# Straight code for experts and feed-forward, single gathers and scatters in turn, butterflies for the folded weights

### What is the reference?

```python
# feed-forward, INTER = 1024; fwht is the normalized Walsh-Hadamard transform, x is layer-normed
x = fwht(x * SU_ug) / SCALE
x_up, x_gate = x @ W_up.T * (Wscale_ug[:INTER] * SCALE), x @ W_gate.T * (Wscale_ug[INTER:] * SCALE)
x = fwht(silu(x_gate) * x_up * SU_dp) / SCALE
x = x @ W_down.T * (Wscale_dp * SCALE)

# experts, E = 64, top 8 of 64, capacity 128 tokens for each expert, inner width 96
xe = zeros((E, 128, 256)).at[flat_e, pos].set(x_rep, mode='drop')
g, u = split(einsum('ech,ehf->ecf', xe, gate_up_proj), 2)
ye = einsum('eci,eih->ech', silu(g) * u, down_proj)
y = sum over the 8 choices of topw * ye[flat_e, pos]
```

### What was edited?

The fold loads the two weight matrices on one queue and the scales on another; VectorE does the transform across 128-row blocks by additions and subtractions (three stages for the down weights, one for gate and up), so that TensorE does one product for each 512 columns. The feed-forward layer is unrolled over its chunks, takes the layer norm chunk by chunk, splits the low parts between VectorE and GpSimd, and its first products wait for four pieces. The experts are unrolled; GpSimd gathers one expert and scatters the one five before it in turn, with no operation between, indexes directly from the index table, and the sums are read back in four pairs of transfers, each added when it has landed.

```diff
+        STAGES = 3
+
+        jobs = [(w_dn[:, 2 * n:2 * n + 2, :].rearrange("p c n -> p (c n)"), [(c, D) for c in (2 * n, 2 * n + 1)]) for n in range(KI // 2)] + \
+               [(w_ug[:, a1, 512 * c:512 * c + 512], (a1, c)) for c in range(QU) for a1 in range(KD)]
...
+            sp.dma_start(raw_dn[0][:], wdn_dram.rearrange("(k p) n -> p k n", p=P)).then_inc(dn_in, 16)
+            sp.dma_start(raw_ug[:], wug_dram.rearrange("(k p) n -> p k n", p=P)).then_inc(ug_in, 16)
...
+            pe.wait_ge(had_in, START + 16)
+            for n, (dst, of) in enumerate(jobs):
+                if n < KI // 2:
+                    pe.wait_ge(dn_ready, START + 2)
+                else:
+                    pe.wait_ge(ug_ready, START + 2 * (of[1] + 1))
...
+                if n < KI // 2:
+                    moving = raw_dn[STAGES % 2][:, 2 * n:2 * n + 2, :].rearrange("p c n -> p (c n)")
+                    nc.tensor.matmul(ps[n % 4][:], had[:, 2, :], moving, start=True, stop=True).then_inc(folded, 1)
+                else:
+                    a1, c = of
+                    nc.tensor.matmul(ps[n % 4][:], had[:, 0, :], sum_ug[:, a1, 512 * c:512 * c + 512], start=True, stop=True).then_inc(folded, 1)
...
+            v.wait_ge(dn_in, START + 16)
+            for stage in range(STAGES):
+                span = 1 << stage
+                lower, upper = (raw_dn[stage % 2][:].rearrange("p (g two s) n -> p g two (s n)", two=2, s=span)[:, :, i, :] for i in range(2))
+                plus, minus = (raw_dn[(stage + 1) % 2][:].rearrange("p (g two s) n -> p g two (s n)", two=2, s=span)[:, :, i, :] for i in range(2))
+                for to, op in ((plus, ALU.add), (minus, ALU.subtract)):
+                    ins = nc.vector.tensor_tensor(to, lower, upper, op)
+                    if stage == STAGES - 1:
+                        ins.then_inc(dn_ready, 1)
+                    else:
+                        step.done(ins)
+                if stage < STAGES - 1:
+                    step.wait()
+            v.wait_ge(ug_in, START + 16)
+            for c in range(QU):
+                at = slice(512 * c, 512 * c + 512)
+                nc.vector.tensor_tensor(sum_ug[:, 0, at], raw_ug[:, 0, at], raw_ug[:, 1, at], ALU.add).then_inc(ug_ready, 1)
+                nc.vector.tensor_tensor(sum_ug[:, 1, at], raw_ug[:, 0, at], raw_ug[:, 1, at], ALU.subtract).then_inc(ug_ready, 1)
+                if c == 0:
+                    v.wait_ge(scales_in, START + 64)
+                scale(c)
+            for n in range(KI // 2, len(jobs)):
...
-        PIECES = [(w_ug[:, k, c:c + 512], ug[0][:, k, c:c + 512], ug[1][:, k, c:c + 512]) for c in range(0, 2 * INTER, 512) for k in range(KD)] + \
+
+        PIECES = [(w_ug[:, k, c:c + 512], ug[0][:, k, c:c + 512], ug[1][:, k, c:c + 512])
+                  for q in range(2) for c in (512 * q, INTER + 512 * q) for k in range(KD)] + \
                  [(w_dn[:, j:j + 2, :], dn[0][:, j:j + 2, :], dn[1][:, j:j + 2, :]) for j in range(0, KI, 2)]
+
+        def wait_pieces(engine, n):
+            engine.wait_ge(w_lo_v, START + n // 2)
+            engine.wait_ge(w_lo_p, START + n // 2)
...
+                if c == 0 and j % 4 == 0:
+                    wait_pieces(pe, 4 * (j // 4 + 1))
+                if c == 0 and t == 0:
+                    wait_pieces(pe, len(PIECES))
...
-                pool.wait_ge(w_hi, START + n + 1)
-                nc.gpsimd.tensor_tensor(lo, w, hi.bitcast(F32), ALU.subtract).then_inc(w_lo, 1)
-            with pool.Fori(0, NC) as c:
+                if n % 2 == 1:
+                    pool.wait_ge(w_hi, START + n + 1)
+                    nc.gpsimd.tensor_tensor(lo, w, hi.bitcast(F32), ALU.subtract).then_inc(w_lo_p, 1)
...
+            high(0, 4)
+            root(0)
+            to_features(0)
+            high(4, len(PIECES))
...
+                    if j == 2 and c + 1 < NC:
+                        root(c + 1)
...
-            layer_norm_statistics(nc, v, x_res, stats, mv, rstd, dve, var_ready, std_ready)
...
+            statistics(0)
+            low(0, 4)
+            normalize(0)
+            features_lo(0)
+            low(4, len(PIECES))
...
-                if not last:
+                    if c + 1 < NC and j == 1:
+                        statistics(c + 1)
+                    if c + 1 < NC and j == 3:
+                        normalize(c + 1)
...
-    STEP, G, R = 16, 4, 8
+
+    R, LAG = 8, 5
...
             for par in range(2):
-                sp.wait_ge(added[par], 16 * (E // 2))
-                sp.dma_start((x_res, odd)[par][:], sums_dram[par][0:T, :].rearrange("(t p) d -> p t d", p=P)).then_inc(back[par], 16)
+                wait_added(sp, E - 2 + par)
+            for i in range(BACK):
+                for par in range(2):
+                    sp.dma_start((x_res, odd)[par][:, BT * i:BT * i + BT, :],
+                                 sums_dram[par][P * BT * i:P * BT * (i + 1), :].rearrange("(t p) d -> p t d", p=P)).then_inc(back[i], 16)
...
-                pool.wait_ge(hT_psum, count(e + G - R))
-                pool.wait_ge(weight_ready, count(e + G - R))
-                carry_on_pool(nc, waits_p, 1 + m // G, carried, before(i))
-                for n in range(m, m + G):
-                    nc.gpsimd.indirect_dma_start(rows[n % R][:], None, rows_dram, bass.IndirectOffsetOnAxis(slot[n][:, 0:1], 0))\
-                      .then_inc(gathered[n % R], 16)
-
...
-                n = (m - G) % STEP
-                pool.wait_ge(y_ready, count(e - G + 1))
-                wait_added(pool, i, m, G + 2)
-                carry_on_pool(nc, waits_p, 1 + STEP // G + m, carried, carried_before)
-                nc.gpsimd.indirect_dma_start(sums_dram[n % 2], bass.IndirectOffsetOnAxis(slot[n][:, 0:1], 0), y[n % R][:], None,
-                                             bounds_check=T + P - 1, oob_is_err=True, compute_op=ALU.add).then_inc(added[n % 2], 16)
...
-            def tail():
-                for m in range(G):
-                    scatter(E // STEP, E + m, m, PER * (E // STEP) - G)
...
+            def gather(e):
+                if e >= R:
+
+                    pool.wait_ge(hT_psum, START + e - R + 1)
+                    pool.wait_ge(y_ready, START + e - R + 1)
+                nc.gpsimd.indirect_dma_start(rows[e % R][:], None, rows_dram, bass.IndirectOffsetOnAxis(slot_token[:, e:e + 1], 0))\
+                  .then_inc(gathered[e % R], 16)
+
+            def scatter(e):
+                pool.wait_ge(y_ready, START + e + 1)
+                if e >= 2:
+                    wait_added(pool, e - 2)
+                nc.gpsimd.indirect_dma_start(sums_dram[e % 2], bass.IndirectOffsetOnAxis(slot_token[:, e:e + 1], 0), y[e % R][:], None,
+                                             bounds_check=T + P - 1, oob_is_err=True, compute_op=ALU.add).then_inc(added[e % 2], 16)
+
+            for e in range(E + LAG):
+                if e < E:
+                    gather(e)
+                if e >= LAG:
+                    scatter(e - LAG)
...
+                if e >= 1:
+                    weigh(e - 1)
+            for i in range(BACK):
+                v.wait_ge(back[i], START + 32)
+                mine = x_res[:, BT * i:BT * i + BT, :]
+                nc.vector.tensor_tensor(mine, mine, odd[:, BT * i:BT * i + BT, :], ALU.add).then_inc(summed, 1)
```

More of the change, by code:

```diff
@@ L743, in mlp_weights @@
         raw_ug = sb("raw_ug", [P, KD, 2 * INTER], F32)
-        raw_dn = sb("raw_dn", [P, KI, D], F32)
+        sum_ug = sb("sum_ug", [P, KD, 2 * INTER], F32)
+        raw_dn = [sb(f"raw_dn{i}", [P, KI, D], F32) for i in range(2)]
         had = sb("had", [P, 4, P], F32)
@@ L749, in mlp_weights @@
         sc_d = sb("sc_d", [P, D], F32)
-        ps = [pb(f"ps{i}", [P, 512], F32) for i in range(2)]
-        landed, folded, scaled = sem("landed"), sem("folded"), sem("scaled")
+        ps = [pb(f"ps{i}", [P, 512], F32) for i in range(4)]
+        dn_in, ug_in, had_in, scales_in = sem("dn_in"), sem("ug_in"), sem("had_in"), sem("scales_in")
+        dve, dn_ready, ug_ready = sem("dve"), sem("dn_ready"), sem("ug_ready")
+        folded, scaled = sem("folded"), sem("scaled")
         block = start()
-        NLOAD = 7
@@ L786, in _, with scale @@
         @block.vector
         def _(v):
-            v.wait_ge(landed, START + 16 * NLOAD)
-            for n, (dst, sign, scale, _) in enumerate(jobs):
+            step = Steps(v, dve)
+            step.begin(0)
+            def scale(n):
+                dst, of = jobs[n]
                 v.wait_ge(folded, START + n + 1)
-                nc.vector.scalar_tensor_tensor(dst, ps[n % 2][:, 0:dst.shape[-1]], sign, scale, ALU.mult, ALU.mult)\
-                  .then_inc(scaled, 1)
+                if n < KI // 2:
+                    for i, (c, w) in enumerate(of):
+                        ins = nc.vector.scalar_tensor_tensor(w_dn[:, c, :], ps[n % 4][:, w * i:w * i + w], su_d[:, c:c + 1], sc_d[:], ALU.mult, ALU.mult)
+                else:
+                    a1, c = of
```

(177 more changed lines are left out.)

174 lines of the change are left out of this document (70 added, 104 removed).

### What did one profiled run look like?

The page is one execution under the profiler, slowest core; times in us unless marked ns, Lnnn a source line. Parts: engine busy times, 40 slices in busy tenths (PEclk is TensorE's granted clock), DMA queues, the critical chain, the costliest instruction groups (busy, mean ns, idle before and its releaser), DMA issues. The chain is left out here.

```text
span 4199.9 us, 60170 instructions
## 1 busy us (share of the span) xinstructions
PE 3325.2 (79%) x20508; PEld 2123.8 (51%) x20508; DVE 2177.5 (52%) x4985; ACT 1691.8 (40%) x3538; POOL 1273.0 (30%) x1468
## 2 busy tenths in 40 slices
PE   5888889789969898989987989998255389994452
PEld 2344435368844444537873444455145357764342
DVE  2766667332256676753226766674722344547321
ACT  1444546423325555663323555565011155541110
POOL 5324241122222222123231221214177200003573
PEclk9899999989979999999997999998577599995676
DMA  4222122100033223200003322313277300003676
GB/s 125 53 58 53 40 62 47 45 1 0 0 73 71 46 66 66 45 14 0 0 13 74 76 58 51 75 34 101 81 158 152 107 1 1 1 17 122 146 157 177
DMA packets 249288, 258.77 MB, mean 62 GB/s; under 512 B 34768, under 2 KB 224336, under 8 KB 248656
## 3 DMA queue, kind: packets, MB, share of 16 engines
q1 hardware_dynamic: 223024, 215.45, 20.4%
q0 software_dynamic: 24576, 37.77, 5.1%
q10 hardware_dynamic: 1440, 2.36, 0.4%
HBM read 167.44 MB, written 86.84 MB: 61 GB/s over the span
## 5 line engine op out<-in xcount | busy, mean ns | idle before, releaser
L681 DVE TENSOR_REDUCE attn_m<-attn_ps_a 128x1 f32<-128x512 f32 (+3 forms) x1920 | 1108.7, 628 | 348.3 <-PE attn_ps_a L523 201.1
L611 ACT ACTIVATE attn_probs<-attn_ps_s 128x512 f32<-128x512 f32 (+2 forms) x1920 | 941.6, 562 | 402.6 <-PE attn_ps_s L455 322.8
L455 PE MATMUL attn_ps_s<-attn_qs,attn_ks 99*128 99x512 bf16 (+3 forms) x2304 | 696.2, 333 | 129.1 <-ACT attn_probs L611 68.9
L523 PE MATMUL attn_ps_a<-attn_ks,attn_qs 96*128 96x512 bf16 (+3 forms) x2304 | 728.6, 337 | 19.8 <-DVE attn_m L681 11.3
L414 POOL TENSOR_SCALAR_AFFINE_SELECT attn_probs<-attn_probs 128x512 f32<-128x512 f32 x384 | 247.2, 649 | 1067.0 <-ACT attn_probs L611 1063.4
L473 PE MATMUL attn_ps_o<-attn_probs,attn_v_aug 128*32 128x512 f32 (+3 forms) x4608 | 457.6, 516 | 4.4 <-POOL attn_probs L414 4.4
L455 PEld LDWEIGHTS attn_ps_s<-attn_qs,attn_ks 99*128 99x128 bf16 x2304 | 209.2, 98 | 481.9 <-ACT attn_probs L611 185.7
L526 PE MATMUL attn_ps_a<-causal_q,ident_b 128*128 128x128 bf16 x1536 | 316.8, 225 | 0.0
L523 PEld LDWEIGHTS attn_ps_a<-attn_ks,attn_qs 96*128 96x128 bf16 x2304 | 227.6, 99 | 151.5 <-DVE attn_m L681 56.2
L884 POOL TENSOR_TENSOR mlp_mid_lo<-mlp_whole,mlp_mid_hi 128x512 fp32r<-128x512 f32 x128 | 164.1, 1287 | 393.5 <-ACT mlp_mid_hi L901 393.5
L473 PEld LDWEIGHTS attn_ps_o<-attn_probs,attn_v_aug 128*32 128x32 f32 x4608 | 123.3, 112 | 247.6 <-issue 201.6
(11 more groups left out here) (279 smaller groups left out, 6163.0 us busy)
## 6 DMA issues: line engine op xcount, KB each, us to landing
stacks<-attn_cq SPq DMA_DIRECT2D x96, 384.0 KB, 2.4
attn_qs<-stacks SPq DMA_DIRECT2D x576, 64.0 KB, 3.5
attn_ks<-stacks SPq DMA_DIRECT2D x270, 128.0 KB, 4.1
moe1e_w_gu<-in_gate_up SPq DMA_DIRECT2D x64, 192.0 KB, 3.3
moe2e_w_gu<-in_gate_up SPq DMA_DIRECT2D x64, 192.0 KB, 3.3
moe_rows<-moe_rows SPq DMA_DIRECT2D x16, 640.0 KB, 4.3
moe_sums<-moe_zeros SPq DMA_DIRECT2D x2, 4224.0 KB, 17.1
moe_sums<-x_res SPq DMA_DIRECT2D x2, 4096.0 KB, 14.2
```

The source lines that it names most:

```text
L455: mm = nc.tensor.matmul(bank[:, w * i:w * i + w], ks[r][0:KALL, h, 128 * kt:128 * kt + 128], qs[r][0:KALL, c, h, q0 - 512 * c:q0 - 512 * c ...
L523: mm = nc.tensor.matmul(bank[:, w * i:w * i + w], qs[r][0:KSUM, qt // 4, h, 128 * (qt % 4):128 * (qt % 4) + 128], ks[r][0:KSUM, h, k0:k0 + w],
L611: nc.scalar.activation(to, of, ACT.Exp, scale=DH ** -0.5).then_inc(p_ready, 1)
L681: nc.vector.tensor_reduce(to, of, AX.X, ALU.max, negate=False).then_inc(mine(u), 1)
```

### What were the times without the change?

| | |
|---|---|
| time before, median of three runs | 4194.89 us (4189.03 to 4196.52) |
| the profiled execution: its own time, its span | 4201.58 us, 4199.9 us |
| busy share: TensorE, VectorE, ScalarE, GpSimd | 79%, 52%, 40%, 30% |
| DMA in the expert stage of layer 8 (slice 39 of 40): mean busy share, rate | 0.7, 157 GB/s |
| fold: first load issued; last folded piece scaled | 805.12 us; 866.84 us |
| feed-forward layer 2: first cast of a weight piece | 868.90 us |
| experts of layer 8: first operation of GpSimd; last scatter off GpSimd | 3906.35 us; 4147.20 us |

### What was expected?

The layers run one after another, with GpSimd pacing the experts; gains of 84 us (experts' pace), 13 (reading back), 27 (fold) and 14 (feed-forward) sum to 138, so 4194.9 becomes about 4057 us, range 4000 to 4115.

### What happened to the run time?

The kernel now needs 2.5% less time.

The changed kernel takes 4089.96 us (median of four runs, 4084.29 to 4097.82), the kernel before 4194.37 us in the same runs: a ratio of 0.9754, with a 95% interval of 0.9733 to 0.9776, or 104 us less. The profiled execution of the changed kernel is its fastest run (4084.29 us, span 4082.5 us), that of before lies above its timed runs, so the two traces differ by 117.4 us. The table takes both traces apart; it explains 111.4 of the 117.4 us. Two values are for the two layers of a kind.

What follows compares the result with a forecast made beforehand.

Steps and rivals of the forecast that it cites:

- the fold: Fold of the weights: would end near 840 us instead of 866.84, with 12 products after the loads, gaining 27 us.
- the feed-forward: Feed-forward layers, first cast to first product: 19.3 us down to about 10, 7 us kept a layer, 14 us in all.
- the experts' pace: Expert layers on GpSimd: 3.73 us an expert would become 3.0, 42 us a layer, 84 us for two layers.
- The round-up to 3.0: Experts: 2.85 us for gather and scatter taken as 3.0, as DMA engines, allowing 2.6 us, would lengthen the landings.
- start and tail: Expert layers: a few us taken off 45 us a layer, leaving 42 us.
- the small carrying operations: Experts on GpSimd: without these operations, gather and scatter in turn would need about 2.85 us an expert.
- a bound on the pace: Experts on GpSimd: the wait for the scatter two before would allow one scatter each 2.33 us.
- Reading back in four pairs: End of expert layers: hides three of four final additions, 8.89 us to about 2.2, 6.5 us a layer, 13 in all.
- The slower end: Experts: gathers between scatters stretch landings from 4.7 to over 8.5 us, 4.25 us an expert, about 4207 us; slower 0.03.

### Why was the prediction right, and where its sum was not?

The forecast was 4057 us, 138 us less, in a range of 4000 to 4115; the change brought 104 us (4089.96 after 4194.37), so direction and range held and the sum was a third too large. Two of its errors cancelled by luck: the fold brought 6 us more than forecast, the feed-forward 5 us less.

**The main cause of the gain is the experts, and there the order.** With the changed experts alone in the old kernel the time fell by 67 us, with the changed fold and feed-forward alone by 40 us. Within the experts, putting back only the order of four gathers and then four scatters cost 44 us by the medians (4133.7 us) and 46 us by the expert layers of the traces: a scatter may start only when the one two before it has landed, which takes 4.6 us at the median, and four in a row make GpSimd stand for it twice a round. The trace shows the wait: of the 54 third and fourth scatters that stood, 52 started 0.8 us after that landing, and what they write had been ready for about 2 us or more. With a gather between two scatters 6.4 us pass from a scatter to the one two later, and the landing is hidden. The Trainium skill, "DMA: Bandwidth & Descriptors", section "Anatomy of one DMA — SWDGE (gpsimd) path", says that a wait on a semaphore happens on the issuing sequencer and that the fixed cost is mostly the confirmation of the landed data. On the wait the trace agrees, with GpSimd standing 0.5 to 2.3 us before 28 of the 32 third and fourth scatters of layer 8 while the order of four was back; what a landing's time consists of no run here shows.

**The term that was too large: the experts' pace.** The forecast took 84 us for two layers, from 3.73 to 3.0 us an expert, times 64. From the first to the last scatter the layers gained 28 us each, 57 us, and 2 us in all before it. Three things went wrong in that term; an estimate from the steps below puts about 11 of the missing 14 us a layer down to the pace of 3.19 instead of 3.0 us, and 3 to the last scatters.

- A scatter's price was read as its length, 1.55 us. What counts on an engine that never waits is from start to start: 1.89 us for a scatter, 1.30 for a gather, 3.19 together, where the forecast added 2.85 and rounded up.
- The round-up to 3.0 was given to busy DMA engines. With the weights of 56 of 64 experts not loaded, their busy share fell from 0.84 to 0.56, and an expert still took 3.19 us. In the steady stretch GpSimd's own issuing is the limit.
- 3.73 us held only in rounds with gathers. The last scatters, without gathers, already came each 2.33 us, so the mean from first to last scatter was 3.56 us (224.2 us for 63 steps) and became 3.11. The forecast had taken off 3 us a layer for start and tail; with 58 steps at 3.0 us and five at 2.33 its own pace would have given some 39 us a layer, not 42.

**The cause named for it was half right.** The forecast had gather and scatter in turn, but what it named as removed from GpSimd's way was the small carrying operations. Put back in the new order they cost 15 us (4104.9 us), 0.1 us an expert; the order cost 44 us. The wait for the landing stood in the forecast as a bound on the pace, not as what the old order paid for.

**Reading back in four pairs** gave 11 us instead of 13: the last addition of 2.29 us stays, as forecast, but the reading starts later. In layer 8 the first transfer is issued 3.85 us after the start of the last scatter (4037.97 after 4034.12 us), before it was 1.75 us (4147.40 after 4145.65), because the changed kernel waits for both sums before it reads either. The transfers themselves take about as long, 26.5 us after 27.7 from the first issue to the last landing.

**The fold** gave 32.8 us instead of 27. VectorE's additions and subtractions began when the down weights had landed, at 813.81 us, and most of their 7.15 us hid behind the load of the other weights, which landed at 819.55. The fold ended near 835.6 us, 4 us ahead of the forecast's 840, though it had started 1.6 us later than before. The forecast set 12 products against 160, but the 160 are counted as the trace does, two for each product that the kernel issues; counted alike, 80 became 12.

**The feed-forward** gave 8.9 us for two layers instead of 14. The way to the first product fell by 10.2 and 10.3 us, a little more than the forecast's 9. But the square root for each chunk costs more than the 2 us a layer that were set off for it: the layer behind the first product became 5.4 and 6.2 us longer, and with the root of the later chunks replaced by a copy it became 8.7 and 9.1 us shorter than that. Two table loads of 1.28 us a chunk make the gating late, and with it a normalization on VectorE that is longer than before (3.13 us for four tiles, after 1.38); TensorE's weight loads then stand 11.1 us a layer for VectorE's products, after 3.9 before and none with the copy. The copy took the loads away and shortened the normalization to 2.15 us in one step, so the share of each stays open. The kernel before was not free of such loads either, with one in seven of its eight chunks, and the forecast did not count what they cost. "ScalarE: Activation LUTs" of the Trainium skill, section "What ACT_TABLE_LOAD costs", gives about 1283 ns for the load, and this trace agrees with 1.28 us; the section "Table sets: the hidden batching unit" says to batch calls by their table set, and 18 us in two layers is what leaving out the later roots won here, the shorter normalization included.

**The slower end** that the forecast named, landings stretched beyond 8.5 us, did not come: in the steady stretch of layer 8 their median is 4.6 us and the longest 5.4 us in the changed kernel.

What stays open: the two traces differ by 117 us and the medians by 104, and 6 us of the 117 lie outside the stretches that the change touches; no run here tells which stretch varies from run to run.

### What carries over to other kernels?

Where an issue must wait for the landing of an earlier one, put other issues of the same engine between them before looking for cheaper issues: the same work in another order was worth 44 us here, the removal of an extra operation, once the order was right, 15. Price an operation on the pacing engine from start to start, where nothing waits, and not by its length. When a phase is cut into chunks, look which function of it needs another activation table, since each chunk then pays for the loads again.

### What was not expected of the hardware?

- The gap of 0.30 us ahead of each indirect transfer on GpSimd does not go away by back-to-back issue, and a 0.2 us operation placed in it costs only about 0.1 us.
- Loading half as many bytes beside the scatters shortens a scatter's median time to landing only from 4.6 to 3.8 us.
- A scatter that has had to wait for a landing starts 0.82 us after it (52 of 54 in the two layers with the order of four put back), where back-to-back issues stand 0.30 us apart. By these two figures a landing that comes just too late costs some 0.5 us beside the wait itself, an estimate.
- VectorE's normalization of four tiles beside GpSimd's subtraction takes 3.13 us in the changed kernel, and 1.38 us for the first chunk, where it stands ahead of the products; in the later chunks of layer 2 its mean rose from 408 to 841 ns a tile, and to 595 ns with the root replaced by a copy. No run changed the normalization alone, so its cause stays open.
